# One audio-tower kernel: how 1/sqrt(variance) gets from columns onto rows, in another form and another order of work

### What is the reference?

```python
def _cnorm(x, g, b):                       # after conv0, conv1, conv2, conv3 and the pooling
    m = jnp.mean(x, axis=1, keepdims=True)
    v = jnp.var(x, axis=1, keepdims=True, ddof=1)
    return (x - m) * jax.lax.rsqrt(v + EPS) * g[None, :, None] + b[None, :, None]

def _forward(x, ...):
    h = relu(_cnorm(_conv(x, conv0_w, conv0_b, 5, 3), n0_w, n0_b))
    h = relu(_cnorm(_conv(h, conv1_w, conv1_b, 4, 2), n1_w, n1_b))
    h = relu(_cnorm(_conv(h, conv2_w, conv2_b, 2, 1), n2_w, n2_b))
    h = relu(_cnorm(_conv(h, conv3_w, conv3_b, 2, 1), n3_w, n3_b))
    f = transpose(h); z = gelu(gelu(f @ w1 + b1) @ w2 + b2)
    ...                                    # weights of positions, pooled = einsum(wmat, f)
    return relu(_cnorm(pooled, n4_w, n4_b))

h = _forward(x, ...)                       # x is (32, 1, 10240), h is (32, 128, 64)
h = h + attention(_layernorm(h))           # keeps the upper half of the scores
h = h + experts(_layernorm(h))             # 16 experts, 2 layers
```

### What does the change do?

The reciprocal deviations are split into a high and a low fp32r part (`rsplit`, `rst0s`), by two more GpSimd operations in `rootn` and by two VectorE operations for conv0. A new matmul, `turn` (`turn0`), has the 8 (64 for conv0) split columns as weights and an fp32r identity as moving operand, and leaves them as rows in PSUM. ScalarE copies the rows into `rT` (`rT0`), whose other rows are zero. `spread` then takes constant 0/1 selectors of 128x128 in fp32r as weights and `rT` as moving operand, one matmul for each 128 columns as before. The selectors and the blank rows are made once at the start. There are 16 such transfers for conv0 (88 rows out), 32, 16 and 8 after conv1, conv2 and conv3, and 8 of two blocks after the pooling. Two kinds of VectorE `tensor_scalar` become `scalar_tensor_tensor`. The output of conv3 and the transposes of `f` go to other PSUM banks (`pA[1]`, `pM[1]`), and every engine's list is in a new order: the new steps are listed some steps behind their producers, and the work after conv3 (`var(3)`, `spread(3)`, first MLP layer) of a group moves from the end of one turn of `body` into the next, as do the second half of conv1 and `x_transposes`. The order is shown for TensorE's `body` alone, and there in part.

```diff
+        rst0s = sb("rst0s", [128, 2, 4 * PH], F32R)
+        rT0 = sb("rT0", [128, 128], F32R)
         xs = sb("xs", [KQ, N])
...
+        rsplit = {n: [sb(f"rsplit{n}_{r}", [128, 2, 4], F32R) for r in range(len(y[n]))] for n in KINDS}
+        rT = {n: [sb(f"rT{n}_{r}", [128, 128], F32R) for r in range(len(y[n]))] for n in KINDS}
...
-        pC3, pFT = pM[0], pT
+        pC3, pFT = pA[1], pM[1]
...
 
+            def turn0(g, k):
+                if g == k == 0:
+                    pe.wait_ge(s_pick, 3)
+                pe.wait_ge(s_rs0, 2 * g + k + 1)
+                mm(pF[0:8 * PH, 0:128], rst0s[:, :, :].rearrange("p l q -> p (l q)"), ident_r[:, :]).then_inc(s_rp0, 1)
+
             def spread0(g, k):
-                pe.wait_ge(s_rst0w, 2 * g + k + 1)
+                pe.wait_ge(s_rt0, 2 * g + k + 1)
                 for b in range(4):
-                    m = mm(pF[0:KQ, 128 * b:128 * b + 128], rst0w[:, b, :], ident)
+                    m = mm(pF[0:KQ, 128 * b:128 * b + 128], sel0[0:KT0, b, :], rT0[0:KT0, :])
                 m.then_inc(s_rb0, 1)
...
                     m = mm(var_bank[n][:, b:b + 1], sq[n][buf][:, 128 * b:128 * b + 128], cst[:, ONES:ONES + 1])
                 m.then_inc(ns[n]["var"], 1)
 
+            def turn(n, idx, buf=0):
+                pe.wait_ge(ns[n]["rstd"], idx)
+                mm(var_bank[n][0:8, 0:128], rsplit[n][buf][:, :, :].rearrange("p l b -> p (l b)"), ident_r[:, :])\
+                    .then_inc(ns[n]["rp"], 1)
+
             def spread(n, idx, buf=0, blocks=4):
-                pe.wait_ge(ns[n]["rstd"], idx)
+                pe.wait_ge(ns[n]["rt"], idx)
                 for b in range(blocks):
-                    m = mm(var_bank[n][:, 128 * b:128 * b + 128], rstd[n][buf][:, b:b + 1].to_broadcast([128, 128]), ident)
+                    m = mm(var_bank[n][:, 128 * b:128 * b + 128], sel[0:KT, b, :], rT[n][buf][0:KT, :])
                 m.then_inc(ns[n]["rb"], 1)
...
@@ -1179,6 +1254,14 @@
                 sc.wait_ge(s_xs, 2 * g + k + 1)
                 need(sc, s_xst, STACKED * (2 * g + k))
                 do(xh[:, :], xs[:, :], ACT.Copy).then_inc(s_xh, 1)
+
+            def rows0(g, k):
+                sc.wait_ge(s_rp0, 2 * g + k + 1)
+                do(rT0[0:8 * PH, :], pF[0:8 * PH, 0:128], ACT.Copy).then_inc(s_rt0, 1)
+
+            def rows(n, idx, buf=0):
+                sc.wait_ge(ns[n]["rp"], idx)
+                do(rT[n][buf][0:8, :], var_bank[n][0:8, 0:128], ACT.Copy).then_inc(ns[n]["rt"], 1)
 
             def relu0(g, k, t):
                 n = PH * (2 * g + k) + t
...
@@ -1275,8 +1358,14 @@
                 do(wch[:, t, :], wc_raw[:, t, :], ACT.Copy).then_inc(s_wch, 1)
 
             sc.wait_ge(s_const, 32)
+            do(ident_r[:, :], ident, ACT.Copy).then_inc(s_pick, 1)
+            do(sel0[:, :, :].rearrange("p b (j t) -> p (b j) t", t=RP),
+               cst[:, PICK0:PICK0 + 4 * PH].unsqueeze(2).to_broadcast([128, 4 * PH, RP]), ACT.Copy).then_inc(s_pick, 1)
+            do(sel[:, :, :], cst[:, PICK:PICK + 4].unsqueeze(2).to_broadcast([128, 4, 128]), ACT.Copy).then_inc(s_pick, 1)
+            sc.wait_ge(s_blank, 1)
 
             def opening():
...
-            def spread_0(g, k):
-                need(ve, s_rb0, 2 * g + k)
-                V.tensor_copy(rst0w[:, :, :].rearrange("p b (j t) -> p (b j) t", t=RP),
-                              rstd0[:, :].unsqueeze(2).to_broadcast([128, 4 * PH, RP])).then_inc(s_rst0w, 1)
+            def split_0(g, k):
+                need(ve, s_rp0, 2 * g + k)
+                V.scalar_tensor_tensor(out=rst0s[:, 0, :], in0=rstd0[:, :], scalar=1.0,
+                                       in1=cst[:, ZERO:ZERO + 1].to_broadcast([128, 4 * PH]), op0=ALU.mult,
+                                       op1=ALU.add).then_inc(s_rh0, 1)
+                ve.wait_ge(s_rh0, 2 * g + k + 1)
+                V.tensor_tensor(rst0s[:, 1, :], rstd0[:, :], rst0s[:, 0, :].bitcast(F32), ALU.subtract).then_inc(s_rs0, 1)
 
...
-                    link(V.tensor_scalar(over[:, b, :], cst[:, RAMP:RAMP + TN + 1], cums[:, b:b + 1], 0.0,
-                                         ALU.add, ALU.max), b == GB - 1)
+                    link(V.scalar_tensor_tensor(out=over[:, b, :], in0=cst[:, RAMP:RAMP + TN + 1],
+                                                scalar=cums[:, b:b + 1],
+                                                in1=cst[:, ZERO:ZERO + 1].to_broadcast([128, TN + 1]),
+                                                op0=ALU.add, op1=ALU.max), b == GB - 1)
...
-                    x = V.tensor_scalar(dst[:, b, :], src[:, b, :], mv[which][:, b, 0:1], lr[which][:, b:b + 1],
-                                        ALU.subtract, ALU.mult)
+                    x = V.scalar_tensor_tensor(out=dst[:, b, :], in0=src[:, b, :], scalar=mv[which][:, b, 0:1],
+                                               in1=lr[which][:, b:b + 1].to_broadcast([128, D]),
+                                               op0=ALU.subtract, op1=ALU.mult)
...
                 po.wait_ge(ns[n]["eps"], idx)
-                root(rstd[n][buf][:, 0:blocks], vare[n][buf][:, 0:blocks]).then_inc(ns[n]["rstd"], 1)
+                root(rstd[n][buf][:, 0:blocks], vare[n][buf][:, 0:blocks]).then_inc(ns[n]["root"], 1)
+                po.wait_ge(ns[n]["root"], idx)
+                keep(rsplit[n][buf][:, 0, 0:blocks], rstd[n][buf][:, 0:blocks]).then_inc(ns[n]["rhi"], 1)
+                po.wait_ge(ns[n]["rhi"], idx)
+                G.tensor_tensor(rsplit[n][buf][:, 1, 0:blocks], rstd[n][buf][:, 0:blocks],
+                                rsplit[n][buf][:, 0, 0:blocks].bitcast(F32), ALU.subtract).then_inc(ns[n]["rstd"], 1)
 
...
+            for t in [rT0] + [x for n in KINDS for x in rT[n]]:
+                G.memset(t[:, :].bitcast(F32), 0.0)
+            G.memset(rsplit[4][0][:, :, :].bitcast(F32), 0.0).then_inc(s_blank, 1)
...
 # TensorE, from body
+                conv1(gd, 1, 0, range(0, 4))
+                turn0(gc, 0)
+                if 0 <= gf < NG:
+                    queries(gf)
+                spread(1, 4 * gd + 2, 1)
+                if 0 <= ge < NG:
+                    turn(3, ge + 1)
+                spread0(gc, 0)
...
+                turn(1, 4 * gd + 3)
                 conv0(gc, 0, 1)
+                if 0 <= gf < NG:
+                    values(gf)
+                conv2(gd, 0)
...
                 pe.wait_ge(ns[1]["eps"], 4 * gd + 4)
                 spread(1, 4 * gd + 3)
...
+                pe.wait_ge(ns[1]["eps"], 4 * gc + 2)
+                turn(1, 4 * gc + 1)
+                conv3(gd)
+                spread(1, 4 * gc + 1)
```

More of the change, by code:

```diff
@@ L218, in build @@
         s_pad1, s_pad2 = sem("h1_pads"), sem("h2_pads")
-        ns = {n: {x: sem(f"n{n}_{x}") for x in ("y", "sq", "var", "eps", "rstd", "rb", "z", "act", "hi", "lo")}
+        ns = {n: {x: sem(f"n{n}_{x}") for x in ("y", "sq", "var", "eps", "root", "rhi", "rstd", "rp", "rt", "rb", "z", "act", "hi", "lo")}
               for n in KINDS}
@@ L667, in body @@
                 if 0 <= ge < NG:
-                    mlp2(ge, 0)
+                    spread(3, ge + 1)
+                conv1(gd, 1, 0, range(4, 8))
+                conv1(gd, 1, 1, range(0, 4))
+                pe.wait_ge(s_xs, 2 * gc + 1)
+                quad_form(gc, 1)
+                if 0 <= ge < NG:
+                    mlp1(ge, 0)
+                if 0 <= ge < NG:
+                    mlp1(ge, 1)
+                var(1, 4 * gd + 3)
+                conv1(gd, 1, 1, range(4, 8))
+                conv0(gc, 0, 0)
+                if 0 <= ge < NG:
+                    pe.wait_ge(s_g1, 4 * ge + 1)
+                    mlp1(ge, 2)
+                if 0 <= ge < NG:
+                    pe.wait_ge(s_g1, 4 * ge + 2)
+                    mlp1(ge, 3)
+                turn(1, 4 * gd + 3)
+                conv0(gc, 0, 1)
+                if 0 <= gf < NG:
+                    values(gf)
+                conv2(gd, 0)
+                pe.wait_ge(s_h0l, 16 * gc + 1)
+                conv0(gc, 0, 2)
+                pe.wait_ge(ns[1]["rt"], 4 * gd + 3)
+                var(1, 4 * gd + 4, 1)
+                pe.wait_ge(s_h0l, 16 * gc + 2)
+                conv0(gc, 0, 3)
+                if 0 <= ge < NG:
+                    mlp2(ge, 0)
+                pe.wait_ge(ns[1]["eps"], 4 * gd + 4)
+                spread(1, 4 * gd + 3)
+                pe.wait_ge(s_h0l, 16 * gc + 4)
+                var0(gc, 1)
+                if 0 <= ge < NG:
+                    mlp2(ge, 1)
+                pe.wait_ge(ns[1]["z"], 4 * gd + 3)
+                turn(1, 4 * gd + 4, 1)
+                if 0 <= gf < NG:
+                    e_transposes(gf)
+                spread(1, 4 * gd + 4, 1)
+                conv0(gc, 0, 4)
                 pe.wait_ge(s_eps0, 2 * gc + 2)
                 conv0(gc, 0, 5)
+                if 0 <= gf < NG:
+                    attend(gf)
+                if 0 <= ge < NG:
+                    mlp2(ge, 2)
```

(321 more changed lines are left out.)

1375 lines of the change are left out of this document (651 added, 724 removed).

### What does the profiler show before the change?

One profiled execution on the slowest core, in us unless ns is written; L12 is line 12 of the kernel. 1 busy time (PEld: TensorE's weight loads), 2 busy tenths in 40 slices (PEclk: granted clock), 3 DMA queues, 4 the chain that ended last, 5 costly groups with the idle time before them and its releaser, 6 DMA issues. The chain is left out here.

```text
span 810.4 us, 11571 instructions
## 1 busy us (share of the span) xinstructions
PE 724.2 (89%) x3785; PEld 595.5 (73%) x3785; DVE 461.3 (57%) x1709; ACT 319.3 (39%) x563; POOL 284.5 (35%) x393
## 2 busy tenths in 40 slices
PE   4278879999999999999999999999999998978616
PEld 2156768788888888888888888888888887756415
DVE  4366252562659664966496538664866286393460
ACT  0213333353355445544544454544554433431111
POOL 1123252543355135423542344334443442401000
PEclk9997889999999999999999999999999997685555
DMA  5000304111010201020102010101010100010200
GB/s 185 27 26 11 88 1 140 31 65 36 1 37 0 89 1 43 2 89 1 43 2 81 8 43 2 60 29 34 1 58 22 40 21 0 20 40 0 59 0 7
DMA packets 26860, 29.25 MB, mean 36 GB/s; under 512 B 7936, under 2 KB 20656, under 8 KB 26544
## 3 DMA queue, kind: packets, MB, share of 16 engines
q1 hardware_dynamic: 26800, 28.51, 11.7%
HBM read 16.57 MB, written 3.28 MB: 24 GB/s over the span
## 5 line engine op out<-in xcount | busy, mean ns | idle before, releaser
L374 PE MATMUL pA<-h,wch 128*128 128x512 f32 x640 | 215.1, 418 | 5.1 <-POOL h L2340 5.1
L374 PEld LDWEIGHTS pA<-h,wch 128*128 128x128 f32 x640 | 122.1, 196 | 36.0 <-issue 7.6
L374 PE MATMUL pA<-h,wcl 128*128 128x512 f32 x320 | 129.7, 405 | 0.0
L1735 DVE SCALAR_TENSOR_TENSOR h<-pZ,h 128x512 fp32r<-128x512 f32 x128 | 86.7, 686 | 60.8 <-ACT h L1176 60.4
L2336 POOL TENSOR_TENSOR rstd<-vare,cst 128x4 f32<-128x4 f32 (+1 forms) x64 | 64.9, 1014 | 157.4 <-DVE vare L1742 157.4
L1176 ACT ACTIVATE h<-pZ 128x512 fp32r<-128x512 f32 x128 | 73.9, 596 | 66.5 <-PE pZ L374 66.5
L1176 ACT ACTIVATE y<-y,vec 128x512 f32<-128x512 f32 (+1 forms) x64 | 49.5, 784 | 77.5 <-DVE y L1747 77.5
L374 PE MATMUL pZ<-xst,w0s 101*128 101x512 f32 x128 | 60.3, 495 | 19.8 <-DMA xst<-xl 15.4
L374 PEld LDWEIGHTS pA<-h,wcl 128*128 128x128 f32 x320 | 62.3, 195 | 15.5
L2340 POOL TENSOR_SCALAR h<-y 128x512 fp32r<-128x512 f32 x48 | 30.3, 631 | 114.7 <-ACT y L1176 114.7
L2364 POOL TENSOR_TENSOR h<-y,h 128x512 fp32r<-128x512 f32 x48 | 66.4, 1384 | 2.4
(11 more groups left out here) (176 smaller groups left out, 1306.6 us busy)
## 6 DMA issues: line engine op xcount, KB each, us to landing
wr<-sums SPq DMA_DIRECT2D x64, 128.0 KB, 2.0
xst<-xh SPq DMA_DIRECT2D x64, 66.0 KB
xt<-in_x SPq DMA_DIRECT2D x16, 176.0 KB
xst<-xl SPq DMA_DIRECT2D x32, 66.0 KB
wr<-in_wr SPq DMA_DIRECT2D x2, 1024.0 KB, 5.7
sums<-wr SPq DMA_DIRECT2D x2, 1024.0 KB, 4.6
xst<-xh SPq DMA_DIRECT2D x32, 44.0 KB
g<-in_wconv SPq DMA_DIRECT2D x1, 1024.0 KB, 7.7
```

The lines of the kernel that those rows point to most:

```text
L374: return nc.tensor.matmul(out, lhs, rhs, start=start, stop=stop)
L1735: V.scalar_tensor_tensor(out=h0[:, 1, j, :, 1:1 + NW], in0=pZ[t % 2][:, :].rearrange("p (b w) -> p b w", b=2), scalar=0.0, in1=h0[:, 0, j, ...
```

### How fast was the old version?

| | before |
|---|---|
| median of 3 runs | 813.01 us |
| the profiled execution: its own time / its span | 812.2 / 810.4 us |
| PE busy / PEld busy | 724.2 us (89%) / 595.5 us (73%) |
| DVE busy | 461.3 us (57%) |
| ACT busy | 319.3 us (39%) |
| POOL busy | 284.5 us (35%) |

### Did it help?

Run time went down by 0.97%.

| | before | after |
|---|---|---|
| median of 19 runs each | 813.74 us | 805.79 us |
| ratio to before, 95% interval | | 0.9903 (0.9878 to 0.9928) |
| profiled execution: span | 810.4 us | 804.6 us |
| PE busy / span less PE busy | 724.2 / 86.2 us | 699.3 / 105.3 us |
| ACT busy, POOL busy | 319.3, 284.5 us | 354.9, 313.3 us |

What follows compares the result with a forecast made beforehand. The prediction took TensorE to bound the kernel mostly where the change acts. It summed 813 - 26 (cheaper transfers) + 8 (opening and end) + 2 (gaps of the new order) = 797 us, range 782 to 814 us with 8 chances in 10.

Steps and rivals of the forecast that it cites:

- TensorE bounds the middle of the kernel: From 300 to 400 us TensorE is busy for all of 100.00 us, so TensorE time saved there is saved from the kernel.
- The new spread costs half of the old: TensorE's transfers: 0.9 us old, 0.42 new plus 0.10 turn; about 0.38 us saved each, some 70 bound ones, 26 us.
- The opposite way out: Spreads on TensorE: 128-column fp32r no cheaper than fp32, turns and longer chains on top, 835 us; slower by over 1% 0.13.
- Longer chains give 8 us back: Opening and end, where TensorE waits for chains: four or five deviations on the path, plus selectors at the start, 8 us.
- I add 2 us for gaps of the new order: TensorE's stretch without any idle time can only gain some gaps from the reordered lists: 2 us added.
- in the full stretch the order hides them: Full stretch: the new order hides the added steps off TensorE, two GpSimd operations, turn and ScalarE copy per deviation.

### Why the forecast named the right direction and twice the gain

The forecast was 797 us, 16 less than before; measured are 805.79, 8 less than 813.74.

Main cause: the change is two changes that pull against each other. The new form of the transfer saves 18.2 us (new order with the old form 823.96 us, with the new form 805.79 us). The new order of the lists, with the other PSUM banks and whatever else is not the form, costs 10.2 us by itself (823.96 against 813.74 us). The larger part of that, about 7 us, is that `conv0` gets its stacked x too late. GpSimd's `x_low`, which makes the low part of the scaled x, now stands behind another 1.19 us operation, and SyncE holds back all nine copies, which take it 7.1 us, until it is done. In the new order with the old form, `x_low` put one step earlier brings back 6.3 us. With the six copies of the high part `xh` released from that wait, the order costs 3.1 us (808.63 against 805.58 us, both with the old form) instead of 10.2, and the changed kernel takes 788.13 us. These medians are good to 2 to 4 us, so the 7 is rough; what makes the rest of the order's cost is open.

- **TensorE bounds the middle of the kernel.** Right: it was busy for 100 of 100 us before, and 97.9 after.
- **The new spread costs half of the old.** Right, a little optimistic. The forecast took 0.42 us for four fp32r matmuls and 0.10 for the turn, against 0.90 for the old spread. Measured are, in the mean of a steady group, 0.47 (0.39 at best), 0.07 and 0.87, and 0.33 us saved for each of 9.5 transfers instead of 0.38. Over the kernel it supposed 26 us; TensorE's busy time is 24.9 us less. The opposite way out, that 128 fp32r columns cost as much as fp32, did not come: 4 records in 0.39 us.
- **Longer chains give 8 us back.** The size was wrong, and another miss hides it. Without split, turn and copy (the selectors stay) the kernel takes 797.53 us, 8.3 us less, which looks like the 8. But 8.4 us of TensorE's own busy time go with them and only 2.0 us of the rest of its span. So nearly all of it is the turns, which the forecast had already booked at 7 (70 of 0.10 us) under TensorE, and the chains cost some 2 us. Against that, the cheaper spreads alone save 26.4 us (823.96 - 797.53) where the forecast had 34 (70 of 0.48 us). The form as a whole, forecast at 18 us (34 - 7 - 8, rounded), measures 18.2 (26.4 - 8.3): right in part by luck, as two misses of 6 to 8 us cancel.
- **"I add 2 us for gaps of the new order": this step failed.** It was put in as a remainder, with no row behind it, and the order measures 10.2 us. The forecast looked at TensorE's list and at the new steps, and took it that "in the full stretch the order hides them". It never followed the inputs of `conv0` through the new lists, though `stack_x`, `x_high` and `x_low` have other places in those of SyncE, ScalarE and GpSimd. Before, 4.7 us lay between the last copy being sent and `conv0`; after, it is 1.38 us, and TensorE waits for 1.03 of these in every group; it would be there 0.35 us behind the last copy. Of these 4.3 us that are lost some 1.3 come from ScalarE's list, 1.2 from GpSimd's and 1.7 from TensorE's, which reaches `conv0` sooner. Between 60 and 700 us the waits for `xst` sum to 10.3 us where it was 5.1.
- **With that step right the sum comes out:** 813 - 26 + 8 + 10 = 805 us, measured 805.79, with the luck just named in its 26 and 8.

DMA: Bandwidth & Descriptors of the Trainium skill ("Anatomy of one DMA — SWDGE (gpsimd) path", a section on copies that GpSimd issues) says that a wait on a semaphore is done by the issuing sequencer before it sends the copy, not by the DMA engines. The trace agrees for the copies here, which SyncE issues: with the wait for `xl` ahead of the first copy the six `xh` copies started 2.75 us after `xh` was done (308.42 to 311.17), and with it behind them 0.07 us after (294.75 to 294.82).

### What carries over to other kernels?

When a change touches the form of a step and the order of the lists, time them apart; here one saved 18 us and the other cost 10. In a reordered kernel follow each input of the bounding engine back through every list, and write down how long it was ready before it was needed: here 4.7 us between copy and use had become 1.38, with a 1.03 us wait in them. A wait placed ahead of a row of copies should name only what the first copy reads; moving one such wait was worth 17.7 us after the change (805.79 to 788.13 us), more than the change itself, and 8.2 before it. And a sum that comes out can hold misses that cancel: leaving out one part of the change at a time showed two here.

### What did the runs show of the hardware?

- Repeated short waits came with a lower clock. In the old order with the turn right ahead of the spread, TensorE stopped for 0.4 to 1.7 us at nearly every transfer of the steady stretch; it was busy 89.8% from 300 to 400 us at a granted clock of 0.90, where the kernel after, busy 97.9%, had 1.00. Of 927 us of span, about 307 were at the lower level (1.2 GHz), against 146 of 805. TensorE's busy time for the same matmuls was 772.5 us against 699.3, and the rest of its span 154.2 against 105.3. Which of the waits brings the clock down no run shows.
- In a full stretch 3.4 us at the lower level cost 1.7 us: two groups in a row of the kernel before were 82.05 us apart, and the next two, with such a dip in them, 83.8. TensorE: Matmul & The Clock Gate of the Trainium skill ("Terms") puts the penalty at the throttled time times the share of pulses held back, one half here, and the trace agrees.
- An fp32r matmul of 128 columns with fresh weights of 128 columns took 0.10 us (0.39 for four). One with 8 columns of weights and the same 128 columns took 0.06 us, and the pair of matmuls behind it 0.51 us instead of 0.47. An fp32 matmul with 128 columns of weights took 0.20 us with 128 moving columns and also with one.
